# Attention over 128-token rows in float32: a ScalarE copy one exponential earlier, one output matmul ahead of a block of transposes

## The diff under test

ScalarE copies the first half of the second group's transposes after four exponentials of group 2t+1 in place of five. TensorE does the first of the four output matmuls of group 2t-4, with that output's waits, between the projection and the second half of the first group's transposes; the other three stay where all four were.

```diff
@@ ScalarE
                 exponentials(r, 2 * t, peeled, range(7, 8))
-                exponentials(r, 2 * t + 1, peeled, range(0, 5))
+                exponentials(r, 2 * t + 1, peeled, range(0, 4))
                 keep_probsT(r, 2 * t - 1, peeled, 0)
-                exponentials(r, 2 * t + 1, peeled, range(5, 8))
+                exponentials(r, 2 * t + 1, peeled, range(4, 8))
                 keep_probsT(r, 2 * t - 1, peeled, 1)
@@ TensorE
-            def output(r, n, peeled):
+            def output(r, n, peeled, pairs):
                 if not exists(r, n, peeled):
                     return
                 s = parts(n)
-                pe.wait_ge(u_kept[s], uses(r, n))
-                if n % 2 == 0:
-                    pe.wait_ge(u_kept[parts(n + 1)], uses(r, n + 1))
-                else:
-                    pe.wait_ge(attn_kept[parts(n - 1)], uses(r, n - 1))
-                for k in range(PAIRS):
+                if 0 in pairs:
+                    pe.wait_ge(u_kept[s], uses(r, n))
+                    if n % 2 == 0:
+                        pe.wait_ge(u_kept[parts(n + 1)], uses(r, n + 1))
+                    else:
+                        pe.wait_ge(attn_kept[parts(n - 1)], uses(r, n - 1))
+                for k in pairs:
                     last = nc.tensor.matmul(o_pairs[:, :, k, :], uT[:, n % 2, k, :], w_o_all, start=True, stop=True)
-                last.then_inc(o_made[s], 1)
+                if PAIRS - 1 in pairs:
+                    last.then_inc(o_made[s], 1)
@@ TensorE, step
                 transpose_probs(r, 2 * t - 2, peeled, 0)
                 project(r, 2 * t + 4, peeled)
+                output(r, 2 * t - 4, peeled, range(0, 1))
                 transpose_probs(r, 2 * t - 2, peeled, 1)
-                output(r, 2 * t - 4, peeled)
+                output(r, 2 * t - 4, peeled, range(1, PAIRS))
                 project(r, 2 * t + 5, peeled)
                 transpose_probs(r, 2 * t - 1, peeled, 0)
-                output(r, 2 * t - 3, peeled)
+                output(r, 2 * t - 3, peeled, range(PAIRS))
                 transpose_probs(r, 2 * t - 1, peeled, 1)
```

## What the kernel has to compute

```python
# x: (64, 128, 128, 64)
xn = (x - moving_mean) * rsqrt(moving_var + BN_EPS) * gamma + beta
q = xn @ Wq + bq
k = xn @ Wk + bk
v = xn @ Wv + bv
scores = einsum('bhid,bhjd->bhij', q, k) * 64 ** (-0.5)
attn = softmax(scores, axis=-1)
out = einsum('bhij,bhjd->bhid', attn, v)
return xn + (out @ Wo + bo)
```

## Baseline

| | before |
|---|---|
| median time, us | 5043.77 |
| profiled execution: its own time / its span, us | 5046.96 / 5045.0 |
| TensorE matmuls busy | 4926.9 us, 98% |
| GpSimd busy | 4520.9 us, 90% |
| VectorE busy | 4401.3 us, 87% |
| ScalarE busy | 4320.2 us, 86% |
| granted TensorE clock, share of full | 0.999 |
| share of the chain that ended last | PE 52%, ACT 38%, issue 9% |

### One profiled run, no edit

The page is one execution under the profiler, slowest core; times in us unless marked ns, Lnnn a source line. Parts: engine busy times, 40 slices in busy tenths (PEclk is TensorE's granted clock), DMA queues, the critical chain, the costliest instruction groups (busy, mean ns, idle before and its releaser), DMA issues.

```text
span 5045.0 us, 171155 instructions
## 1 busy us (share of the span) xinstructions
PE 4926.9 (98%) x51224; PEld 3965.0 (79%) x51224; DVE 4401.3 (87%) x6946; ACT 4320.2 (86%) x18948; POOL 4520.9 (90%) x2824
## 2 busy tenths in 40 slices
PE   7999999999999999999999999999999999999999
PEld 5777777777777777777777777777777777777777
DVE  6888888888888888888888888888888888888887
ACT  6888888888888888888888888888888888888887
POOL 6999899999999899989898999999898989898987
PEclk9999999999999999999999999999999999999999
DMA  6888888888888888888888888888888888888886
GB/s 130 162 161 162 161 162 161 161 161 161 161 161 161 162 162 162 162 161 161 161 162 162 162 161 161 161 161 162 161 161 162 162 162 162 161 161 161 162 161 126
DMA packets 4294233, 806.24 MB, mean 160 GB/s; under 512 B 4294208, under 2 KB 4294208, under 8 KB 4294208
## 3 DMA queue, kind: packets, MB, share of 16 engines
q1 hardware_dynamic: 4294208, 805.93, 79.7%
HBM read 537.10 MB, written 268.44 MB: 160 GB/s over the span
## 4 chain that ended last, share of the span: by engine, by line
PE 52%; ACT 38%; issue 9%; DVE 0%; SPq 0%; ACTq 0%; DMA 0%; DVEq 0%
ACT probs L318 27%; PE score_ps L590 20%; PE probsT_ps L625 12%; PE u_ps L609 10%; PE uo_ps L609 9%; ACT g L345 6%; ACT probsT L333 5%; PE uo_ps L648 0%; PE g_ps L635 0%; ACTq L344 0%; DMA bias_col<-in_L_conv_bv 0%; DVE attn L434 0%; PE u_ps L571 0%; DVE row_stat L468 0%; SPq L191 0%
## 5 line engine op out<-in xcount | busy, mean ns | idle before, releaser
L318 ACT ACTIVATE probs<-score_ps,neg_top 128x128 f32<-128x128 f32 x8192 | 2939.9, 394 | 652.8 <-DVE neg_top L478 652.7
L265 POOL TENSOR_TENSOR x_weighted<-x_in,row_weights 128x1024 f32<-128x1024 f32 x1024 | 2401.2, 2368 | 32.0 <-DMA x_in<-in_x 32.0
L318 ACT ACTIVATION_READ_ACCUMULATOR probs<-score_ps,neg_top 128x1 f32 x8192 | 1913.3, 234 | 0.0
L625 PEld LDWEIGHTS probsT_ps<-ident,probs 128*128 128x128 f32 x8192 | 900.3, 141 | 883.4 <-issue 882.8
L468 DVE TENSOR_REDUCE row_stat<-score_ps 128x8 f32<-128x1024 f32 x1024 | 1250.5, 1221 | 321.0 <-PE score_ps L590 321.0
L287 POOL TENSOR_TENSOR y<-attn,x_scaled_rows 128x512 f32<-128x512 f32 x768 | 980.9, 1277 | 486.0 <-DVE attn L434 486.0
L625 PE MATMUL probsT_ps<-ident,probs 128*128 128x128 f32 x8192 | 1286.4, 280 | 79.8 <-ACT probsT L333 14.4
L276 POOL TENSOR_TENSOR x_scaled_rows<-x_weighted,out_bias 128x512 f32<-128x512 f32 x1024 | 1199.4, 1197 | 0.0
L648 PE MATMUL uo_ps<-w_o,uT 128*128 128x128 f32 x8192 | 1083.3, 275 | 2.8 <-DVE attn L434 1.9
L635 PE MATMUL g_ps<-xT,w_g 128*128 128x512 f32 x2048 | 1052.6, 596 | 9.4 <-ACT g L345 5.9
L590 PE MATMUL score_ps<-xT,g 64*128 64x128 f32 x16384 | 1053.7, 278 | 1.0 <-ACT probs L318 1.0
(11 more groups left out here) (70 smaller groups left out, 2429.4 us busy)
## 6 DMA issues: line engine op xcount, KB each, us to landing
x_quads<-in_x SPq DMA_DIRECT2D x4096, 64.0 KB, 2.2
x_in<-in_x SPq DMA_DIRECT2D x1024, 256.0 KB, 3.2
out<-y SPq DMA_DIRECT2D x1024, 256.0 KB, 2.4
norm_row<-in_L_conv_gamma SPq DMA_DIRECT2D x1, 32.0 KB, 3.7
norm_row<-in_L_conv_beta SPq DMA_DIRECT2D x1, 32.0 KB, 3.7
norm_row<-in_L_conv_moving_mean SPq DMA_DIRECT2D x1, 32.0 KB, 4.2
norm_row<-in_L_conv_moving_var SPq DMA_DIRECT2D x1, 32.0 KB, 4.3
norm_row<-in_L_conv_bo SPq DMA_DIRECT2D x1, 32.0 KB, 4.2
```

Source lines behind the costliest of these rows:

```text
L265: nc.gpsimd.tensor_tensor(x_weighted[:, n % 4, :, 0:2 * C].rearrange("p s (h c) -> p s h c", h=2), x_in[:, n % 8, :, None, :].broadcast_to ...
L318: last = nc.scalar.activation(probs[:, n % 4, q, :], score_ps[n % 2][:, q // PAIRS, q % PAIRS * W:(q % PAIRS + 1) * W], ACT.Exp, bias=neg_ ...
L625: last = nc.tensor.transpose(probsT_ps[:, q * W:(q + 1) * W], probs[:, n % 4, half * HALF + q, :], ident[:])
```

## A guess before measuring

TensorE, together with ScalarE, was taken to bound the kernel; 0.21 + 0.08 = 0.29 us a step, 148 us in 512 steps, gave 4895 us, taken as 4892 us, 8 times in 10 between 4866 and 4945.

## Timing with the edit

Run time went down by 2.7%.

The changed kernel takes 4907.26 us (median of 4 runs, 4906.01 to 4908.15) beside 5043.68 us of the kernel before on the same chip: a ratio of 0.9729, 95% interval 0.9712 to 0.9746, so 136 us less. 512 steps share that out at 0.266 us each.

The account below looks back on a forecast made before the run.

Parts of the forecast that it names:

- The wait for the copy: Before the second group's second transposes: ScalarE's copy starts 0.21 us earlier, one exponential (0.34 us) less ahead; 0.07 us idle remains.
- The gap ahead of the first group's second transposes: On TensorE after the projection: about 0.2 us of moved output work closes 0.08 us of idle time.
- The sum: Both gaps on TensorE together: 0.21 + 0.08 = 0.29 us a step, 148 us in 512 steps, so 4895 us.
- Room on ScalarE for the exponential that moves behind the copy: On ScalarE: the moved exponential runs while TensorE makes scores, where ScalarE has time to spare; no size given.
- The rival by which u would come late: Moved output matmul waits for u, holding the first group's second transposes: 0.1 us a step slower, 5095 us; slower 0.08.

## Review

### Why the time fell by 136 us, and where the prediction was off

**The main cause is ScalarE's earlier copy.** TensorE makes four transposes into a bank, then has output matmuls to do, and can overwrite the bank only when ScalarE has copied it. Before, the copy started 0.84 us behind the start of the transposes (2510.28 to 2511.12), since a fifth exponential went first, and TensorE stood still for about 0.3 us in each step (the output ahead of the next transposes took 1.206 us, where it takes 0.893 us unheld). With that copy moved alone the kernel took 4913.2 us against 5043.2: 130 us of the changed kernel's 136. The output pair moved alone took 5044.6 us, no difference. The rest of the 136 us, 6 us by the medians, is what the pair adds to the earlier copy; the intervals do not resolve it.

**The wait for the copy: right in mechanism, a little small.** The prediction took 0.34 us of exponential away from the copy, capped by the end of the copy's own transposes, and came to 0.21 us a step. The cap was there: the copy starts 0.63 us behind the start of its transposes, 0.21 us sooner. The wait fell by 0.26 us, because TensorE also followed sooner, 0.75 us behind the copy's start and not 0.80, as the prediction had kept it: the copy itself takes 0.60 us where it took 0.65. The idle time was read a little small as well, 0.28 us and not 0.31: it was compared with transposes and an output of 1.36 us, whose transposes had just been held by a copy and took 0.465 us; where nothing holds them they take 0.437.

**The gap ahead of the first group's second transposes: closed, but the sum was wrong to count it.** The prediction put down 0.08 us for the output pair moved in front of those transposes and added it to the first term. The projection there did go from 0.94 to 0.86 us, and the transposes behind it from 0.465 to 0.437 us. But TensorE now came sooner to its second projection, and that one waits until ScalarE has copied the last `g` out of the same bank. That wait cost 0.10 us: the rest of the output and the projection took 0.699 and 0.933 us, and 0.670 and 0.861 us once `g` was copied sooner. So the term of 0.08 us came to 0.01. This is the step that failed: it asked what the moved matmul fills, and not what stands next in TensorE's order. The timeline of the changed kernel, with ScalarE's copy, the weight load and the first of the projection's two passes:

```profile
2507.89 0.69 ACT L345 ACTIVATE g<-g_ps,g_bias 128x512 f32<-128x512 f32 x1
...
2508.70 0.19 PEld L635 LDWEIGHTS g_ps<-xT,w_g 128*128 128x128 f32 x1
2508.73 0.67 PE L635 MATMUL g_ps<-xT,w_g 128*128 128x512 f32 x1
```

The copy ends at 2508.58, the weight load starts 0.12 us later, and the matmul is recorded with 0.67 us, 0.08 us more than the median of its kind in the same steps, 0.59 us. The same place in the kernel before (copy of `g`, then the loads of the projection's two passes, merged):

```profile
2508.50 0.70 ACT L345 ACTIVATE g<-g_ps,g_bias 128x512 f32<-128x512 f32 x1
...
2509.31 0.30 PEld L635 LDWEIGHTS g_ps<-xT,w_g 128*128 128x128 f32 x2
```

There too the load starts 0.11 us behind the end of the copy at 2509.20, as soon as a load that waits for a copy starts in these traces (0.11 to 0.12 us): the order had nothing to spare, which could have been read beforehand. It cost nothing then: the matmul started 0.11 us behind the load, at 2509.42, and the projection took 0.86 us, as it does where the copy comes sooner. With ScalarE's copy of `g` one exponential sooner, and the output still split, the changed kernel took 4877.1 us and the projection 0.86 us, which shows the wait to be the cause; the same sooner copy without the moved pair took 4912.4 us, no gain over the copy of transposes moved alone. The Trainium skill, in "TensorE: Matmul & The Clock Gate", section "Step-by-step: what each phase is for", says that weight loads can be pulled ahead of matmuls in flight while the matmuls keep their order; the trace agrees, with loads 0.11 us ahead of their matmul where nothing holds them and 0.03 us where the copy does.

**The sum.** Predicted 0.21 + 0.08 = 0.29 us a step; measured 0.264 + 0.081 - 0.071 = 0.274 us, times 512 is 140 us. The two profiled executions lie 139 us apart (5046.96 and 4908.15), the medians 136 us. The forecast of 4892 us was 15 us low: 3 us since it was set below its own sum of 4895, 8 us by the terms, and 4 us between trace and medians. That the terms miss by only 0.016 us is in part luck: 0.07 us too much for the moved pair was mostly made good by 0.05 us too little for the copy.

**Room on ScalarE for the exponential that moves behind the copy: right, but for its place.** Its wait for the row maxima shrank from 652.7 to 479.2 us in the whole span, and TensorE's scores take as long as before to within 0.001 us. The exponential itself starts at 2510.80 in the changed kernel, during the last output (from 2510.10) and not during the scores (from 2511.60), as the prediction had it.

**The rival by which u would come late: did not happen.** The prediction feared that the moved pair waits for VectorE's copy of u, but read that this copy ends at 2507.72, 0.34 us ahead of the transposes at 2508.06. The pair goes in front of them, behind an unheld projection, at about 2507.98 (2507.12 + 0.86), so the lead was 0.26 us. The copy ends at 2507.10 in the changed kernel, 0.28 us ahead of the matmul at 2507.38, whose projection is at its unheld 0.86 us.

### What to carry to other kernels

Where two engines hand one buffer back and forth, measure from start to start what the waiting engine needs from "made" to "free", and put just that much independent work between; an instruction taken out from ahead of the copy gives back its full length only until the copy catches up with its own input (0.21 of 0.34 us here). Before counting a closed gap as gain, go on to the next wait in the engine's order and read how close its release already is: here the copy ended 0.11 us ahead of the load, just what a waiting load needed, so nothing was spare, and the 0.08 us of saving ended there until ScalarE's order was changed too. A few hundredths saved at one gap are worth something only if no later wait absorbs them, so such edits have to be tried together as well as apart: the moved pair was worth nothing alone and 35 us with both of ScalarE's copies made sooner.

### What the runs showed of the hardware

A ScalarE instruction's recorded length is not what it costs ScalarE, but it is what an engine that waits for it sees. In the kernel before, exponentials that follow each other every 0.34 us are recorded at 0.36 us behind a wait and lengthen to 0.45 us through the queue; the copy of transposes reads 0.60 us behind a wait and up to 0.69 us far behind one. Two exponentials of the kernel before, one late in the row and, further on, one just behind a wait:

```profile
2502.55 0.45 ACT L318 ACTIVATE probs<-score_ps,neg_top 128x128 f32<-128x128 f32 x1
...
2505.78 0.36 ACT L318 ACTIVATE probs<-score_ps,neg_top 128x128 f32<-128x128 f32 x1
```

With the same work, the mean exponential went from 394 to 377 ns by the change. The rows fit with ScalarE waiting once more in each step and starting its row afresh; why the recorded lengths grow is not shown. The copy that TensorE waits for is shorter in this way as well, and that accounts for the 0.05 us by which the wait for it fell more than predicted: averaged over some 120 steps of each trace, this copy takes 0.653 us before, 0.600 in the changed kernel and 0.630 with `g` copied sooner, and TensorE's next transposes start 0.145, 0.142 and 0.143 us behind its recorded end.

A short wait of TensorE can hide in a busy matmul, as the 0.67 us pass did: both the busy share (99%) and the chain (PE 99%) then show an engine that never waits. Between 500 and 4500 us of the changed kernel TensorE is recorded as busy for 4000.00 of 4000 us, with about 0.15 us of waiting in every step (0.10 us at the second projection, 0.05 us ahead of the last transposes). The Trainium skill, in "Perfetto Trace Analysis", section "Tensor Engine Instruction (MATMUL, LD_WEIGHTS)", says that the end of a matmul is computed from its size and a delay of its reads, and not observed. Here two passes of one size are recorded with 0.59 and 0.67 us, so size alone does not set the length. The Trainium skill, in "Perfetto Trace Analysis", section "Per-instruction lifecycle: what the profiler-reported window actually captures", says that the passing on of a semaphore lies outside the recorded window on every engine; these traces agree, with 0.11 to 0.12 us from the end of a ScalarE copy to the start of the weight load that waited for it.
